# A macaron layer on eight cores: three accumulation banks, two norms transposed by DMA, a two-tap convolution, gates by exp and ln, and the first delta products one period earlier

## The chip, the cores and the metric

The program runs on the 8 cores of one Trainium2 chip (two dies, cores 0 to 3 and 4 to 7). Every core runs the same program on its own batch element, 8192 tokens of 1024 channels, and no core waits for another. The metric is the device time in microseconds (us) of the slowest core.

## The reference

Three residual blocks are computed one after the other: half a feed-forward block, a gated delta-rule attention, and the same half feed-forward block again. Each begins with a layer norm without learned weights.

```python
def _L0_ffn_ref(hidden_states, W, b, lora_down, lora_up, down_aux, up_aux):
    lilora_weight = up_aux @ (lora_up @ (lora_down @ down_aux))
    base = jnp.einsum('bsi,oi->bso', hidden_states, W) + b
    return base + jnp.einsum('bsi,oi->bso', hidden_states, lilora_weight)

# attention: 16 query heads, 4 key/value heads, 64 channels each
q = _short_conv(x @ Wq.T, cwq)            # causal, 4 taps per channel; k and v alike
beta = jax.nn.sigmoid(x @ Wbeta.T + b_beta)
g = jax.nn.silu(x @ Wgate.T)
gk = -jnp.exp(A_e) * jax.nn.softplus(gk_raw + dt_e)
q, k = _l2norm(q), _l2norm(k)
def step(S, inp):
    S = S * jnp.exp(gt)[..., None, None]
    kS = jnp.einsum('bhd,bhde->bhe', kt, S)
    S = S + bt[..., None, None] * (kt[..., :, None] * (vt - kS)[..., None, :])
    return (S, jnp.einsum('bhd,bhde->bhe', qt, S) * D ** (-0.5))
o = o * jax.lax.rsqrt(jnp.mean(o * o, axis=-1, keepdims=True) + 1e-05) * rms_w
y = (o * g).reshape(Bb, Tt, Cc) @ Wproj.T

x = x + 0.5 * _L0_ffn_ref(_layernorm(x), ...)
x = x + _L0_attn_ref(_layernorm(x), ...)
x = x + 0.5 * _L0_ffn_ref(_layernorm(x), ...)
```

## The kernel before

All weights stay in SBUF. The core's tokens are cut into 64 tiles of 128, and each tile keeps its residual stream in one of six buffers `xr`. A loop over *periods* p is written out by hand for each engine. In period p the engines work on five tiles at once: n1 = p+1 (first norm LN1, first feed-forward halves f10 and f11, second norm LN2 with its transposes), a = p (projections kv, q0, q1, g0, g1 and the convolutions ckv, cq0, cq1), q = p-1 (the delta products inside a chunk of 64 tokens and the six levels that invert a triangular matrix by squaring), s = p-2 (the recurrence over the two chunks, and the output norm) and w = p-3 (output projection wp0 and wp1, third norm LN3, last halves f20 and f21).

PE's work comes in two sizes. A dense group fills one PSUM bank of 512 columns: token-major (wp, f1, f2: 8 matmuls of 512 columns) or feature-major (kv, q, g: 32 matmuls of 128 columns) or a convolution (16 matmuls of 128 columns: 4 taps on each of 4 channel blocks, each tap a diagonal 128x128 matrix `dg`). The dense groups take turns on two banks D, in the order of the list `DENSE`; a group waits until the group two turns before it has been evicted by ACT or DVE. Between them stand small matmuls of the delta rule (64 columns mostly), named by their functions: `p_first`, `p_e0`, `p_level`, `p_wk`, `p_kq`, `s_first`, `s_second`. All layer norm outputs `hb` are transposed on PE through one further bank TR and evicted to `hT` by ACT (LN1, LN3; L765) or DVE (LN2; L747).

```python
for p in PERIODS:
    a, n1, q, s, w = p, p + 1, p - 1, p - 2, p - 3
    ...
    e.wait_ge(s_St, 5 * (q + 1))      # PE: p_wk, after the last level's DVE add
    p_wk(q)
```

The other engines follow the same periods in orders of their own. DVE adds D to `xr` (`residual`, L620), takes the statistics of the norms, multiplies gates and builds the state. ACT normalizes (L760), evicts projections and convolutions, copies the levels' `EE`, and takes one Tanh for each half of the gate (L783), since silu(x) is x times (1 + tanh(x/2)) halved. POOL computes the reciprocal roots of the norms by `pow`, adds the feed-forward bias to `xr` (L899), forms the decay masks (`Dm`, `bm`, `DbS`, L909 to L913), and evaluates softplus as a polynomial of 23 dependent steps on 128x4 numbers with a `drain` between them (L932 to L961). The head norms of the output come from POOL's `pow` on 16 columns (L986). SP issues the loads and stores of `xr` alone.

The places that the prediction speaks of: PE's end of a period (`p_wk` L394 to `f21`) and its begin (`p_first` L333 to L350, `kv` L301); the chain that LN1's statistics begin (DVE L614, POOL L890 to L894, L909 to L917, L932 to L965, L977, L986, L899, then DVE's `residual` of f10, which waits for L899); and ACT's end of a period (L865, L760, L783, L806 to L815).

Of the kernel before, what the change touches and what calls it, by code (L numbers as in the profile page):

```python
# [7 lines left out]
F32 = mybir.dt.float32  # L8
BF16 = mybir.dt.bfloat16
# [6 lines left out]
ATANH = [1.0 / 3, 1.0 / 5, 1.0 / 7, 1.0 / 9, 1.0 / 11, 1.0 / 13]  # L16
# [16 lines left out]
def host_constants():  # L33
# [15 lines left out]
    m["sel2"] = sel.astype(bf)  # L49
    cst = np.zeros((128, 8), np.float32)  # L50
# [3 lines left out]
    cst[:, 3:7] = -1.0  # L54
# [4 lines left out]
def host_layout(inputs, core):  # L59
# [19 lines left out]
    m["cw"] = np.ascontiguousarray(cw.reshape(12, 128, 4).transpose(1, 0, 2).reshape(128, 48))  # L79
# [6 lines left out]
def build_program(T=8192):  # L86
# [25 lines left out]
    with es:  # L112
# [17 lines left out]
        dg = sb("dg", [128, 48 * 128], BF16)  # L130
# [6 lines left out]
        sel2 = sb("sel2_s", [128, 2], BF16)  # L137
        cst = sb("cst_s", [128, 8], F32)
# [3 lines left out]
        rms4 = sb("rms4", [128, 1], F32)  # L142
        half16 = sb("half16", [128, 16], F32)
# [7 lines left out]
        raw = [sb(f"raw{i}", [128, 12, 131], BF16) for i in range(2)]  # L151
        kvc = [sb(f"kvc{i}", [128, 4, 128], BF16) for i in range(2)]
        qc = [sb(f"qc{i}", [128, 8, 128], BF16) for i in range(2)]
        qt = [sb(f"qt{i}", [128, 8, 128], BF16) for i in range(2)]
        gate = [sb(f"gate{i}", [128, 8, 128], BF16) for i in range(3)]
        th = [sb(f"th{i}", [128, 512], F32) for i in range(2)]
        attn = [sb(f"attn{i}", [128, 2, 2, 4, 64], BF16) for i in range(2)]
        z8 = sb("z8", [128, 8], F32)
        za = sb("za", [128, 4], F32)
        ey = sb("ey", [128, 4], F32)  # L160
        thb = sb("thb", [128, 4], F32)
        sp_ = [sb(f"sp{i}", [128, 4], F32) for i in range(6)]
# [8 lines left out]
        ssq = sb("ssq", [128, 20], F32)  # L171
        eGx = sb("eGx", [128, 8], F32)
        dec = [sb(f"dec{i}", [128, 2, 2], F32) for i in range(2)]
# [3 lines left out]
        sqq = [sb(f"sqq{i}", [128, 16], F32) for i in range(2)]  # L177
# [4 lines left out]
        EGb = sb("EGb", [128, 2, 128], BF16)  # L182
        kvt = sb("kvt", [128, 512], BF16)
# [11 lines left out]
        o2 = [sb(f"o2_{i}", [128, 512], BF16) for i in range(2)]  # L195
        tg = sb("tg", [128, 8, 128], BF16)
        vv = sb("vv", [128, 16], F32)
        cc = sb("cc", [128, 16], BF16)
# [6 lines left out]
        s_init, s_negA, s_lt, s_ltps, s_wf, s_dwps, s_dg, s_bias = [  # L205
            sem(n) for n in ("s_init", "s_negA", "s_lt", "s_ltps", "s_wf", "s_dwps", "s_dg", "s_bias")]
# [854 lines left out]
```

## Time and profile before

| | us |
|---|---|
| three runs | 2958.63, 2958.97, 3018.08 |
| median | 2958.97 |
| span of the profiled execution, slowest core | 2964.2 |
| the eight cores' spans in it | 2949.5 to 2964.2 |
| busy: PE, POOL, DVE, ACT | 2315.0, 1819.5, 1306.8, 1079.8 |

The profile shows one execution on its slowest core (core 2); its own time is taken as that span, since the first and the last instruction bound it, and it stands 5.2 us above the median of the runs. Below, times from the trace are counted from the span's start. A start-to-start difference of two neighbouring PE groups is what a group costs in a full row; the "busy" of a group also holds the pipeline's end, some 0.1 us that the next group covers.

### The profile page before, as it was taken

The numbers are of one execution on the slowest core, as the hardware profiler recorded it, in microseconds if no ns is written. First come the engines' busy times: TensorE is split into PE (matmuls) and PEld (weight loads), VectorE is DVE, ScalarE is ACT, GpSimd is POOL, SyncE is SP. The second block draws the span as 40 slices with busy tenths as digits, with TensorE's granted clock in tenths as the row PEclk, the third lists the DMA queues.
The fourth block names the chain that finished last, engine by engine and source line by source line (L and its number), as shares of the span: only waits on it lengthen the run. The fifth ranks groups of instructions, "written<-read, shape, count | busy, mean of one in ns | idle before, by whom it ended". The sixth has DMA issues, their size and how long they took to land.

```text
span 2964.2 us, 89496 instructions; the slowest of 8 cores (2949.5 to 2964.2 us)
## 1 busy us (share of the span) xinstructions
PE 2315.0 (78%) x33244; PEld 1686.5 (57%) x33556; DVE 1306.8 (44%) x2955; ACT 1079.8 (36%) x1986; POOL 1819.5 (61%) x3340
## 2 busy tenths in 40 slices
PE   1578787887887888788888878878878878878876
PEld 0455565665665555556655556656656556656553
DVE  2244444444444444444444444444444444444434
ACT  0233343343333333343343333333333334333331
POOL 0466666666666666666666665666665666666673
PEclk9889999898898898998899898888889899888998
DMA  9100000000000000000000000000000000000000
GB/s 177 37 2 26 21 30 29 17 30 30 16 31 30 16 31 30 16 30 30 16 30 30 16 30 30 19 28 30 20 27 31 20 27 30 23 23 30 23 9 29
DMA packets 27302, 85.44 MB, mean 29 GB/s; under 512 B 5098, under 2 KB 6122, under 8 KB 26880
## 3 DMA queue, kind: packets, MB, share of 16 engines
q1 hardware_dynamic: 21312, 72.04, 6.7%
q0 software_dynamic: 5568, 7.67, 1.8%
q8 instruction: 278, 4.55, 0.6%
q14 instruction: 144, 1.18, 0.1%
HBM read 53.80 MB, written 33.55 MB: 29 GB/s over the span
## 4 chain that ended last, share of the span: by engine, by line
PE 27%; POOLq 21%; issue 20%; POOL 18%; DVE 6%; DVEq 4%; DMA 2%; ACT 2%; ACTq 0%; SPq 0%
PE D L301 9%; PE D L293 8%; POOL xr L899 5%; POOL qt L977 4%; PE D L310 3%; DVE xr L620 3%; POOLq L943 3%; POOLq L893 3%; POOLq L945 3%; PE TR L317 2%; POOLq L935 2%; DMA xr<-ffn_WT 2%; POOLq L891 2%; PE O L555 2%; POOLq L933 2%
## 5 line engine op out<-in xcount | busy, mean ns | idle before, releaser
L620 DVE TENSOR_TENSOR xr<-xr,D 128x512 f32<-128x512 f32 x384 | 263.6, 687 | 745.1 <-POOL xr L899 470.8
L293 PE MATMUL D<-wf,hT 128*128 128x512 bf16 x1861 | 523.3, 424 | 26.2 <-issue 20.0
L890 POOL TENSOR_SCALAR rs<-mv 128x1 f32<-128x1 f32 x192 | 43.8, 228 | 771.1 <-DVE mv L614 766.0
L760 ACT ACTIVATE hb<-xr,rs 128x1024 bf16<-128x1024 f32 x192 | 238.2, 1240 | 406.1 <-POOL rs L894 400.1
L293 PEld LDWEIGHTS D<-wf,hT 128*128 128x128 bf16 x2048 | 197.8, 105 | 249.6 <-issue 95.4
L899 POOL TENSOR_TENSOR xr<-xr,biasb 128x1024 f32<-128x1024 f32 x128 | 300.7, 2349 | 3.2 <-ACT hb L760 3.1
L301 PE MATMUL D<-hT,wq 128*128 128x128 bf16 x4096 | 298.6, 240 | 0.0
L765 ACT ACTIVATE hT<-TR 128x1024 bf16<-128x1024 bf16 x128 | 131.1, 1024 | 432.9 <-PE TR L317 428.5
L301 PEld LDWEIGHTS D<-hT,wq 128*128 128x128 bf16 x4096 | 283.1, 110 | 0.2
L301 PE MATMUL D<-hT,wg 128*128 128x128 bf16 x4096 | 280.3, 233 | 0.0
L301 PEld LDWEIGHTS D<-hT,wg 128*128 128x128 bf16 x4096 | 264.4, 106 | 24.6 <-issue 9.2
L310 PE MATMUL D<-raw,dg 128*128 128x128 bf16 x3072 | 241.4, 240 | 5.4 <-DVE xr L620 5.4
L293 PE MATMUL D<-wp,og 128*128 128x512 bf16 x899 | 226.3, 394 | 23.0 <-issue 23.0
L384 PE MATMUL PP<-St,EE 64*64 64x64 bf16 x2560 | 98.2, 197 | 165.7 <-ACT EE L790 164.9
L794 ACT ACTIVATE EE<-PP 128x512 bf16<-128x512 f32 x256 | 152.9, 597 | 193.3 <-PE PP L373 164.0
L310 PEld LDWEIGHTS D<-raw,dg 128*128 128x128 bf16 x3072 | 212.6, 108 | 8.5 <-issue 5.9
L986 POOL TENSOR_TENSOR cc<-vv,half 128x16 bf16<-128x16 f32 x64 | 186.7, 2916 | 0.4 <-DVE vv L714 0.2
L384 PEld LDWEIGHTS PP<-St,EE 64*64 64x64 bf16 x2560 | 70.9, 113 | 194.7 <-issue 194.6
L625 DVE SCALAR_TENSOR_TENSOR gate<-th,D 128x512 bf16<-128x512 f32 x128 | 88.0, 687 | 210.2 <-ACT th L783 210.0
L783 ACT ACTIVATE th<-D 128x512 f32<-128x512 f32 x128 | 76.4, 597 | 281.0 <-PE D L301 281.0
L770 ACT ACTIVATE raw<-D 128x512 bf16<-128x512 f32 x192 | 113.4, 590 | 142.7 <-PE D L301 142.7
L323 PE MATMUL TR<-ident_s,kvc 128*128 128x128 bf16 x256 | 31.2, 260 | 168.7 <-DVE z L687 168.7
(161 smaller groups left out, 4687.0 us busy)
## 6 DMA issues: line engine op xcount, KB each, us to landing
xr<-x SPq DMA_DIRECT2D x64, 512.0 KB, 3.5
out<-xr SPq DMA_DIRECT2D x64, 512.0 KB, 2.7
xr<-ffn_WT SPq DMA_DIRECT2D x8, 512.0 KB, 8.5
wq<-wqT POOLq DMA_DIRECT2D x1, 2048.0 KB, 35.3
wg<-wgT POOLq DMA_DIRECT2D x1, 2048.0 KB, 50.3
wp<-wpT POOLq DMA_DIRECT2D x1, 2048.0 KB, 62.6
wkv<-wkvT POOLq DMA_DIRECT2D x1, 1024.0 KB, 20.6
biasb<-ffn_b SPq DMA_DIRECT2D x1, 512.0 KB, 6.2
```

What stands on the lines that cost most here:

```text
L293: i = e.matmul(out=D[b][:, :], lhsT=act_T[:, cb, :], rhs=w[:, cb * C + nh * 512: cb * C + (nh + 1) * 512], start=(cb == 0), stop=(cb == 7))
L301: i = e.matmul(out=D[b][:, blk * 128:(blk + 1) * 128], lhsT=w[:, cb * width + (first + blk) * 128: cb * width + (first + blk + 1) * 128], ...
L310: i = e.matmul(out=D[b][:, blk * 128:(blk + 1) * 128], lhsT=dg[:, ((first + blk) * 4 + j) * 128: ((first + blk) * 4 + j + 1) * 128], rhs=r ...
L384: i = e.matmul(out=PA[cr, h * 64:(h + 1) * 64], lhsT=ee[cr, 1, h, :], rhs=St[(k - 1) % 2][cr, h, :], start=True, stop=True)
L620: e.tensor_tensor(out=half, in0=half, in1=D[b][:, :], op=Alu.add).then_inc(s_dfree[b], 1)
L760: e.activation(out=hb[k][:, :], in_=xr[n % XB][:, :], func=Act.Identity, scale=rs[k][:, 1:2], bias=rs[k][:, 2:3]).then_inc(s_hb[k], 1)
L765: e.activation(out=hT[k][:, :, :], in_=TRb[:, :], func=Act.Copy).then_inc(s_hT[k], 1)
L770: e.activation(out=raw[n % 2][:, first:first + 4, 3:131], in_=D[b][:, :], func=Act.Copy)
L794: e.activation(out=EE[k % 2][:, :, :, :], in_=PB[:, :], func=Act.Copy).then_inc(s_EE, 1)
L899: e.tensor_tensor(out=xr[n % XB][:, :], in0=xr[n % XB][:, :], in1=biasb[:, :], op=Alu.add).then_inc(s_xb[k], 1)
L977: i = e.tensor_tensor(out=qt[q % 2][:, p2 * 4:(p2 + 1) * 4, :], in0=qc[q % 2][:, p2 * 4:(p2 + 1) * 4, :], in1=EGb[:, p2, :].unsqueeze(1).b ...
L986: e.tensor_tensor(out=cc[:, :], in0=vv[:, :], in1=half16[:, :], op=Alu.pow).then_inc(s_c, 1)
```

## The change

The kernel is rewritten around the same five tiles in flight. What changes:

1. Banks. TR is gone; the dense groups take turns on three banks D. LN2's transposes become a dense group `t2`, the small gate projection and the transposes of k write into the bank SB.
2. LN1 and LN3 are no longer transposed by PE. SP issues a `dma_start_transpose` from `hb` to `hT`, both in SBUF, one for each norm and tile; ACT's two evictions go.
3. Convolution. SP copies each evicted projection into `tapA` (channels 0 to 63 of a block) and `tapB` (channels 64 to 127), where partitions 64 to 127 hold the same channels one token later: four DMAs for each of kv, q0, q1 and tile. One matmul of 128 rows then takes two taps at once, with 64 output rows; two such halves stand side by side. The v half of kv is computed token-major, so that only k is transposed.
4. Gates. sigmoid(x) = exp(-ln(1 + exp(-x))) by Relu, Exp, Ln, Exp on ACT in place of Tanh; softplus and beta by Abs, Exp, Ln, Exp on ACT and two DVE operations in place of POOL's polynomial; the output norm by Ln and Exp on ACT in place of POOL's `pow`.
5. Head sums of q and of o are gathered into one strip of SB (`s_sums`), spread again by 8 matmuls (`s_spread`).
6. Order. `p_first` and its exponentials move from the begin of the next period to the end of the tile's own, ahead of f21; LN1's statistics and reciprocal root are taken one period ahead (m = p+2); f21's residual moves to the begin of the next period on DVE; all engines' lists are rewritten.

```diff
-        DENSE = [("kv", 0), ("q0", 0), ("wp0", -3), ("ckv", 0), ("wp1", -3), ("q1", 0), ("cq0", 0), ("f10", 1),
-                 ("f11", 1), ("cq1", 0), ("g0", 0), ("f20", -3), ("g1", 0), ("f21", -3)]
+        DENSE = [("kv", 0), ("q0", 0), ("wp0", -3), ("wp1", -3), ("ckv", 0), ("q1", 0), ("cq0", 0), ("f10", 1),
+                 ("f11", 1), ("cq1", 0), ("g0", 0), ("f20", -3), ("g1", 0), ("t2", 1), ("f21", -3)]
...
-                    for j in range(4):
-                        i = e.matmul(out=D[b][:, blk * 128:(blk + 1) * 128],
-                                     lhsT=dg[:, ((first + blk) * 4 + j) * 128: ((first + blk) * 4 + j + 1) * 128],
-                                     rhs=raw[n % 2][:, first + blk, j:j + 128], start=(j == 0), stop=(j == 3))
+                    for pair in range(2):
+                        for half, tap in enumerate((tapA, tapB)):
+                            i = e.matmul(out=D[b][half * 64:(half + 1) * 64, blk * 128:(blk + 1) * 128],
+                                         lhsT=dg[:, 4 * (first + blk) + 2 * half + pair, :],
+                                         rhs=tap[:, first + blk, 2 * pair:2 * pair + 128],
+                                         start=(pair == 0), stop=(pair == 1))
...
+            def s_sums(s):
+                for k, src in enumerate((q2, o2)):
+                    for b in range(2):
+                        for g in range(4):
+                            i = e.matmul(out=SB[32 * g:32 * (g + 1), 384:512], lhsT=gath[:, 32 * b:32 * (b + 1)],
+                                         rhs=src[:, 2 * g + b, :], start=(k == 0 and b == 0), stop=(k == 1 and b == 1))
...
-            def tanh_of(kind, n, nh):
+            def sigmoid_of(kind, n, nh):
...
-                e.activation(out=th[nh][:, :], in_=D[b][:, :], func=Act.Tanh, scale=0.5).then_inc(s_th, 1)
+                e.activation(out=sg[nh][:, :], in_=D[b][:, :], func=Act.Relu, bias=cst[:, 4:5])
+                e.drain()
+                e.activation(out=sg[nh][:, :], in_=sg[nh][:, :], func=Act.Exp, scale=-1.0, bias=cst[:, 4:5])
+                e.drain()
+                e.activation(out=sg[nh][:, :], in_=sg[nh][:, :], func=Act.Ln, bias=cst[:, 3:4])
+                e.drain()
+                e.activation(out=sg[nh][:, :], in_=sg[nh][:, :], func=Act.Exp, scale=-1.0).then_inc(s_sg, 1)
...
-                    e.tensor_tensor(out=r, in0=d, in1=cst[:, 3:7], op=Alu.pow)
...
-                    for co in (ATANH[3], ATANH[2], ATANH[1], ATANH[0], 1.0):
...
+                    e.tensor_tensor(out=gkf[:, :], in0=zs[:, 0:4], in1=bgrow[:, 8:12], op=Alu.mult)
...
+                for half, tap in enumerate((tapA, tapB)):
+                    hr = slice(half * 64, (half + 1) * 64)
+                    dst = tap[:, :, :].rearrange("q b t -> q (b t)")
+                    e.dma_start(out=dst[0:64, first:first + size],
+                                in_=src[hr, first:first + size]).then_inc(s_tap[kind], 16)
+                    e.dma_start(out=dst[64:128, first:first + size - 1],
+                                in_=src[hr, first + 1:first + size]).then_inc(s_tap[kind], 16)
...
+                    e.dma_start_transpose(out=hT["1"][:, :, :], in_=hb["1"][:, :]).then_inc(s_hT["1"], 16)
...
+                    e.dma_start_transpose(out=hT["3"][:, :, :], in_=hb["3"][:, :]).then_inc(s_hT["3"], 16)
```

SP's list in a period becomes: transpose of LN1, taps of kv, store of the finished tile, taps of q0, load of the next tile (which waits for that store), taps of q1, transpose of LN3.

On PE before, the stretch from `p_wk` to f20 in a full period reads so (hb and TR are LN3's transposes, raw and dg a convolution, cc the spread of the output norm, wg the gate projection, qc and kvc the query-key products, wf a feed-forward half):

```order
L394 MATMUL PP<-TT,eGK 64x64 x8
L317 MATMUL TR<-ident_s,hb 128x128 x8
L310 MATMUL D<-raw,dg 128x128 x16
L555 MATMUL O<-ident_s,cc 64x128 x16
L301 MATMUL D<-hT,wg 128x128 x32
L404 MATMUL PP<-qc,kvc 64x256 x8
L293 MATMUL D<-wf,hT 128x512 x8
```

The same stretch of PE in the changed kernel:

```order
L323 MATMUL D<-hT,wg 128x128 x32
L433 MATMUL PP<-TT,eGK 64x64 x8
L496 MATMUL O<-cc,spread_s 128x128 x8
L315 MATMUL D<-wf,hT 128x512 x8
L443 MATMUL PP<-qc,kvc 64x256 x8
```

The transposes are gone, the convolution has moved ahead of it, `p_wk` now follows the first gate half, and the query-key products follow f20.

On PE before, the begin of a period runs from the sums of q (sel and q, the end of `p_first`) to `p_e0` (id and EE):

```order
L350 MATMUL PP<-sel_s,q 128x2 x8
L413 MATMUL SB<-Vk,TT 64x64 x4
L417 MATMUL SB<-Sbd,nWk 64x128 x2
L421 MATMUL O<-qt,Sbd 128x256 x2
L457 MATMUL TR<-wbg,hT 128x8 x8
L301 MATMUL D<-hT,wkv 128x128 x32
L429 MATMUL SB<-U,Kd 64x64 x4
L435 MATMUL O<-attn,U 64x256 x4
L323 MATMUL TR<-ident_s,kvc 128x128 x4
L301 MATMUL D<-hT,wq 128x128 x32
L358 MATMUL PP<-id_s,EE 64x64 x8
```

In the changed kernel `p_first` ends a period (its last rows are the first seven here), f21 stands behind it, and the next period begins with wbg:

```order
L383 MATMUL PP<-Rh,triA_s 128x256
L384 MATMUL PP<-Rl,triA_s 128x256
L386 MATMUL PP<-sel_s,k 128x2 x2
L389 MATMUL PP<-gkh,triI_s 128x4
L389 MATMUL PP<-gkl,triI_s 128x4
L389 MATMUL PP<-gkh,triA_s 128x4
L389 MATMUL PP<-gkl,triA_s 128x4
L315 MATMUL D<-wf,hT 128x512 x8
L508 MATMUL SB<-wbg,hT 128x8 x8
L323 MATMUL D<-hT,wkv 128x128 x32
L397 MATMUL PP<-id_s,EE 64x64 x8
```

Between `p_first` and `p_e0` PE now has f21, wbg and kv, and nothing of the recurrence or of q0.

On ACT before, the end of a period and the begin of the next (hb2 is LN2, th the gate's tanh, Dx to EGb the exponentials that follow `p_first`, hb1 the next LN1):

```order
L760 ACTIVATE hb2<-xr0,rs2 128x1024
L783 ACTIVATE th0<-D0 128x512
L783 ACTIVATE th1<-D0 128x512
L806 ACTIVATE Dx<-PP 128x256
L812 ACTIVATE ssq<-PP,cst_s 128x20
L813 ACTIVATE eGx<-PP 128x8
L814 ACTIVATE dec1<-PP 128x4
L815 ACTIVATE EGb<-PP 128x256
L760 ACTIVATE hb1<-xr1,rs1 128x1024
```

The same place of ACT in the changed kernel (sg1 is the second gate half; the four operations of the first half stand directly ahead of this piece):

```order
L812 ACTIVATE hb2<-xr0,rs2 128x1024
L920 ACTIVATE nWk0<-PP 128x2x2x64
L925 ACTIVATE Dx<-PP 128x256
L932 ACTIVATE ssq<-PP,cst_s 128x4
L933 ACTIVATE EG1<-PP 128x264
L833 ACTIVATE sg1<-D0,cst_s 128x512
L835 ACTIVATE sg1<-sg1,cst_s 128x512
L837 ACTIVATE sg1<-sg1,cst_s 128x512
L839 ACTIVATE sg1<-sg1 128x512
L812 ACTIVATE hb1<-xr1,rs1 128x1024
```

The first gate half's four operations now stand ahead of LN2 and nWk, and the second half's behind the exponentials; DVE's list has that half's multiplication as the last of the period, ahead of rk2 and bb.

## Rows read from the trace of the kernel before

**Rows 1.** Head of the page.
```profile
span 2964.2 us, 89496 instructions; the slowest of 8 cores (2949.5 to 2964.2 us)
```
**Rows 2.** Timeline of DVE: start us, us, operation; LN2's copy of tiles 2 and 63.
```profile
164.52 0.68 DVE L747 COPY hT<-TR 128x1024 bf16<-128x1024 bf16 x1
...
2856.16 0.68 DVE L747 COPY hT<-TR 128x1024 bf16<-128x1024 bf16 x1
```
**Rows 3.** The chain that ended last, in order of time: start us, us, what.
```profile
1518.13 0.57 PE O L555 x16
...
1529.56 0.26 POOLq L891
...
1558.73 0.25 PE PP L394 x8
...
1573.52 0.26 POOLq L891
```
**Rows 4.** Timeline of PE, from `p_e0` to f10 of one period: start us, us, group.
```profile
1579.91 0.31 PE L358 MATMUL PP<-id_s,EE 64*64 64x64 bf16 x8
...
1582.94 1.07 PE L310 MATMUL D<-raw,dg 128*128 128x128 bf16 x16
...
1587.16 0.61 PE L317 MATMUL TR<-ident_s,hb 128*128 128x128 bf16 x8
1587.61 1.95 PE L301 MATMUL D<-hT,wq 128*128 128x128 bf16 x32
...
1589.98 0.57 PE L521 MATMUL SB<-sel_s,o 128*64 128x2 bf16 x16
...
1592.09 1.67 PE L293 MATMUL D<-wf,hT 128*128 128x512 bf16 x7 [0.16 <-issue]
```
**Rows 5.** Timeline of all engines, from the gate projection to the next period.
```profile
1562.71 1.24 ACT L760 ACTIVATE hb<-xr,rs 128x1024 bf16<-128x1024 f32 x1 [0.23 <-issue]
...
1564.49 0.41 PE L404 MATMUL PP<-qc,kvc 64*64 64x256 bf16 x8
...
1565.37 0.69 DVE L625 SCALAR_TENSOR_TENSOR gate<-th,D 128x512 bf16<-128x512 f32 x1 [1.61 <-ACT th L783]
...
1570.63 0.26 PE L333 MATMUL PP<-kvc 64*64 64x64 bf16 x8
...
1571.92 0.31 PE L413 MATMUL SB<-Vk,TT 64*64 64x64 bf16 x4
...
1572.31 0.28 ACT L812 ACTIVATE ssq<-PP,cst_s 128x20 f32<-128x20 f32 x1 [0.56 <-PE PP L350]
...
1572.60 0.40 ACT L815 ACTIVATE EGb<-PP 128x256 bf16<-128x256 f32 x1
...
1573.29 0.18 DVE L672 RECIPROCAL rk<-ssq 128x4 f32<-128x4 f32 x1
...
1573.61 0.16 DVE L675 TENSOR_TENSOR bb<-beta,rk 128x4 f32<-128x4 f32 x1
...
1575.53 0.61 POOL L911 TENSOR_TENSOR bm<-maskN_s,bb 128x256 f32<-128x256 f32 x1
...
1577.06 0.42 DVE L680 TENSOR_TENSOR EE<-PP,DbS 128x256 bf16<-128x256 f32 x1 [2.93 <-POOL DbS L913]
```
**Rows 6.** Stretches: length, busy us of each engine (count), PEclk, DMA share, GB/s.
```profile
1531.20:1533.80 2.60, 0.00 (x1) 0.00 (x0) 0.70 (x3) 1.66 (x3) 2.46 (x4) 1.00 0.63 205
...
1535.00:1538.00 3.00, 2.67 (x29) 2.16 (x27) 0.75 (x1) 1.37 (x3) 2.79 (x6) 0.52 0.00 0
...
1575.00:1577.80 2.80, 0.17 (x4) 0.02 (x1) 0.73 (x4) 1.76 (x3) 2.66 (x4) 1.00 0.50 187
...
1578.00:1594.00 16.00, 15.23 (x273) 11.25 (x273) 7.71 (x18) 7.97 (x15) 11.98 (x33) 1.00 0.01 3
```
**Rows 7.** Timeline of SP's queue during the setup: one small load of a series.
```profile
67.12 0.43 SPq L1018 DMA_DIRECT2D triI_s<-triI  x1
```
**Rows 8.** The page's DMA issues: count, KB each, median us from issue to landing.
```profile
xr<-x SPq DMA_DIRECT2D x64, 512.0 KB, 3.5
```

More of the change, by code:

```diff
@@ L49, in host_constants @@
     m["sel2"] = sel.astype(bf)
+    gather = np.zeros((128, 2, 32), np.float32)
+    for e in range(2):
+        for r in range(2):
+            gather[r * 64:(r + 1) * 64, e, 2 * e + r] = 1.0
+    m["gath"] = gather.reshape(128, 64).astype(bf)
+    spread = np.zeros((128, 4, 128), np.float32)
+    for half in range(2):
+        for b in range(4):
+            for r in range(2):
+                spread[64 * half + 32 * (b // 2) + 2 * (b % 2) + r, b, r * 64:(r + 1) * 64] = 1.0
+    m["spread"] = spread.reshape(128, 512).astype(bf)
     cst = np.zeros((128, 8), np.float32)
@@ L170, in build_program @@
         q2 = sb("q2", [128, 8, 128], BF16)
[L171 to L173 removed]
+        ssq = sb("ssq", [128, 4], F32)
+        EG = [sb(f"EG{i}", [128, 264], F32) for i in range(2)]
         rk2 = sb("rk2", [128, 4], F32)
@@ new lines, in conv_q, with conv_kv @@
+            def conv_q(kind, n, first):
+                b = open_group(kind, n)
+                conv_channels(b, range(4), first).then_inc(s_dfull[b], 1)
+            def conv_kv(n):
+                b = open_group("ckv", n)
+                conv_channels(b, range(2), 8)
+                for blk in range(2):
+                    for half, tap in enumerate((tapA, tapB)):
+                        for pair in range(2):
+                            h = 2 * blk + half
+                            i = e.matmul(out=D[b][:, 256 + h * 64:256 + (h + 1) * 64],
+                                         lhsT=tap[:, 10 + blk, 2 * pair:2 * pair + 128],
+                                         rhs=dg[:, 4 * (10 + blk) + 2 * half + pair, :],
+                                         start=(pair == 0), stop=(pair == 1))
@@ L438, in s_second, with s_spread @@
                 i.then_inc(s_o, 1)
+            def s_sums(s):
[4 more added lines that the diff above has]
+                                         rhs=src[:, 2 * g + b, :], start=(k == 0 and b == 0), stop=(k == 1 and b == 1))
+                i.then_inc(s_ss, 1)
+            def s_spread(s):
+                for b in range(4):
+                    for half in range(2):
+                        hr = slice(half * 64, (half + 1) * 64)
+                        i = e.matmul(out=O[half][:, b * 128:(b + 1) * 128], lhsT=spread[hr, b * 128:(b + 1) * 128],
+                                     rhs=cc[hr, :], start=True, stop=True)
+                i.then_inc(s_cb, 1)
@@ L671, in dve_program @@
                     e.wait_ge(s_beta, upto(q))
-                    e.reciprocal(out=rk2[:, :], in_=ssq[:, 0:4])
-                    e.tensor_scalar_mul(out=sqq[q % 2][:, :], in0=ssq[:, 4:20], scalar1=0.04096)
+                    e.reciprocal(out=rk2[:, :], in_=ssq[:, :])
                     e.drain()
                     e.tensor_tensor(out=bb[q % 2][:, :], in0=beta[:, :], in1=rk2[:, :], op=Alu.mult).then_inc(s_b, 1)
-                if live(s):
-                    u_of(s, 0)
+                if live(w - 1):
+                    residual("f21", w - 1, 1)
+                    e.drain().then_inc(s_x3, 1)
+                if live(a):
+                    e.wait_ge(s_bg, upto(a))
+                    e.wait_ge(s_zs, upto(a - 1))
+                    e.tensor_tensor(out=z8[:, :], in0=SB[:, 384:392], in1=bgrow[:, 0:8], op=Alu.add).then_inc(s_z, 1)
                 if live(q):
```

686 lines of the change are left out of this document (350 added, 336 removed).

## The prediction

> **What bounds the kernel now.** I read the head of the page first for the time to work against: a span of 2964.2 us [rows 1]. Then DVE's timeline for the period: LN2's copy of tile 2 begins at 164.52 and that of tile 63 at 2856.16 [rows 2], so 61 full periods take 2691.6 us, 44.12 us each; the rest, 272.6 us, is setup, the first two short periods and the emptying. Then the chain of waits for one period: it runs on POOL from LN1's root at 1529.56, through the decay masks, the softplus steps, the output norm's `pow` and the bias add, to DVE's residual of f10 and at last to PE's `p_wk` at 1558.73; PE then works off its second half, DVE takes f21 and the next LN1's statistics, and the same POOL operation stands again at 1573.52 [rows 3]. So 29.2 us of each 44 are a serial chain on POOL and DVE, and the last 14.8 are PE and DVE behind it. PE is full at other times: from `p_e0` at 1579.91 to the end of f10 at 1593.76 its groups follow one another without a hole [rows 4], with a granted clock of 1.00, the upper level of 2.4 GHz [rows 6].
>
> **What the change removes.** LN1's root is now taken a period ahead; the 23 softplus steps and the `pow` of the output norm leave POOL; its bias add for f10 stands early in the list. That breaks the chain: nothing on POOL waits for the period's own f21 any more. What is late next must be walked through on the new lists. I take a hand-over between engines at 0.1 us, an estimate: from POOL's bm to DVE's product behind it are 1.53 us, and two operations like bm's 0.61 leave 0.3 for a drain and a hand-over [rows 5].
>
> **PE's full stretch, `p_e0` to the end of g0.** Before, `p_e0` to the end of f10 is 13.85 us [rows 4]. The new list has the same groups there, less: one transposition of a norm (1587.16 to 1587.61, 0.45), the head sums by 16 tiny matmuls (about 0.5, the busy row 0.57), and half of the two convolutions. A convolution of 16 full matmuls shows 1.07 [rows 4]; 16 matmuls with 64 output rows and 128 columns show 0.57 [rows 3], so 0.5 each, 1.0 for two. That leaves 11.9. Added between these ends: q0 and g0 at 1.88 each (q1's 1.95, less some 0.07 of pipeline end that the next group covers), f11 at 1.67, the third convolution 0.57, the new `s_sums` 0.57 as 16 half-width matmuls, and the small groups of the first chunk, of level 5 and of the k transposes, together 1.5 (in the old stretch `p_e0`, wp0, level 0 and one such first group take 1579.91 to 1582.94, 3.03 in all, of which wp0 is 1.67). Sum 8.1, so the stretch is 20.0 us. I looked for a wait in it: the taps of kv and q0 have 4 us or more between the last issue and their use; those of q1 are tight (below); each level's `EE` comes back from ACT under a dense group. So no wait is counted inside.
>
> **From the end of g0 to the next `p_e0`.** Here ACT sets the time. Counted from the end of g0: 0.1, then the four operations of the first gate half. Each moves 512 columns; half of LN2's 1024-column row is 0.62 [rows 5], four are 2.5, and three drains between them about 0.1 each: 2.8, at 2.9. LN2, which stands behind them, 1.24, at 4.15. nWk, 256 columns like EGb, 0.40, at 4.55. kq, which PE holds back for nWk, 0.1 and 0.41, at 5.05; meanwhile PE has done `p_wk`, the spread and f20 (2.2 us) and stood for 2.4. Then on PE g1 1.88, t2 0.45, and `p_first` 1.0: before it is 1570.63 to 1571.92, 1.29 [rows 5], with the eight sums of q, some 0.3, that go. At 8.4 the products are there. DVE's four attn products lie beside g1 and t2. ACT: 0.1, ssq 0.28, EG 0.40 [rows 5], at 9.2; the second gate half 2.8, at 12.0. DVE: 0.1 and the gate 0.69, at 12.8, and only then rk2 and bb, 0.48 from 1573.29 to 1573.77, at 13.3; POOL's bm and DbS with DVE's start behind them 1575.53 to 1577.06, 1.53, and 0.1, at 14.9; the product 0.42 and 0.1 more: `p_e0` begins at 15.4 [rows 5]. PE's own work in that time is f21, the small gate projection and kv, 3.8 us of the last 7.0, and kv waits for the second gate half's bank until 12.9. So two holes remain in PE's period, 2.4 us ahead of kq and 2.5 ahead of kv, with half a microsecond before `p_e0`.
>
> **The clock.** After a hole of 2.6 us (1531.20 to 1533.80, PE busy 0.00) the granted clock is 0.52 from 1535 to 1538, the lower level of 1.2 GHz for almost all of it, in which 2.67 us of PE work does what 1.4 does at the upper [rows 6]. In the next period as long a hole (1575.00 to 1577.80, PE busy 0.17) leaves it at 1.00 from 1578 on [rows 6]. So such a hole costs between nothing and the half of some 3.4 us. The changed period has two holes of this size; I take one drop for the two, 1.7 us. The bounds are 0 and 3.4.
>
> **Transposes and taps by DMA.** No row shows a DMA inside SBUF, nor one that transposes. The nearest: SP is busy 0.43 us with a small DMA [rows 7], and 512 KB loaded from HBM land 3.5 us after issue [rows 8]. A transpose moves 256 KB. LN1's has a whole half period. LN3's begins when ACT has written hb3: LN3 stands behind cq0's eviction and the copy of k, which by the rows above end about 13 us after `p_e0`, so hb3 is there at 14.3, and f20 is due at 20.5. That is 6.2 us; and f20 may end 2.4 us late before kq suffers. So 8.7 us are free (with 0.1 of SP), the nearest row says 3.5 for twice the bytes, and I put it at nothing. The lower end is nothing too, since PE's saving is counted already; the upper end is the first rival. The taps of q1: raw is written 12.1 us after `p_e0`, four issues of 0.43 end at 14.0, the convolution is due at 17.3, so 3.3 us for the last landing, which is about what the rows show; late by 1.5 us at worst would cost that each period. I count nothing and keep it for the range.
>
> The Trainium skill speaks against this part of the change. "VectorE: DVE Perf Modes", section "The three transpose paths", puts a 128x128 bf16 transpose at 1309 ns by DMA and 390 ns by TensorE; eight in a row would be 10.5 us for a norm (an estimate from that page), which is past the 8.7. "Advanced Engine Details and Errata", section "X-Bar Transpose (TRN2)", says that such transposes are as fast as regular DMAs, by which the row's 3.5 us would hold. PE's eight in 0.45 us [rows 4] are far below the first page's 390 ns each, since they are pipelined, and its DMA figure may be a single one's latency too; no run so far shows it.
>
> **The sum.** 20.0 + 15.4 + 1.7 = 37.1 us a period, 7.0 less than 44.12. Over 61 periods that is 428 us: 2964.2 - 428 = 2536. The setup and the ends of the run I leave as they are: the two first periods have no full lists, and what the DMAs add there (3 us or so a step) the shorter `dg` step and the lighter POOL give back. The profiled span is 5.2 us above the median of the runs, so 2531 for the median. Faster by over 2% means below 2900, about what a measurement can tell.
>
> **Rivals.** *LN3's transpose is late.* Were its time d, every microsecond over 8.7 moves f20, kq and all behind it. With d = 10.5 the period is 38.9 and the time 2531 + 61 x 1.8 = 2641. For it: nothing in the trace prices such a DMA. Against: the 3.5 us of 512 KB.
>
> *Slower than before by the same wait.* It takes 7.0 us more than the free 8.7 to reach the old time, and 2% more at another 1.0: from d = 16.7 us the change is slower. With d = 20 the period is 48.4 and the time 2531 + 61 x 11.3 = 3220. For it only that the path is new on SP and that its source and target both lie in SBUF; against it, that d would have to be five times the row of twice the bytes.
>
> *More holes than walked.* Both holes bring a clock drop, 3.4 us, and the taps of q1 come 1.5 late: 1.7 + 1.5 = 3.2 more, 40.3 a period, 2726. For it: the first-half drops in the trace, and that a walk on one period's rows finds only the waits that it looks for. Against: PE's stretch is denser than before, and dense stretches hold 1.00 [rows 6].
>
> *No gain.* The chain that goes is replaced by one of equal length, if the gate halves took 6 us each in place of 2.8 (then 15.4 becomes 21.8): within 2%, 2900 to 3018. The table functions would have to be twice as slow as Identity over the same columns; nothing points to it.
>
> **How the numbers follow.** Forecast 0.58 (2531; its own range, clock drops of 0 to 3.4 us, 2428 to 2640); LN3's transpose late, but under 15 us, 0.17; more holes 0.16; no gain 0.04; slower 0.05. Faster 0.91, within 2% 0.04, slower 0.05. For eight in ten I go from 2430, no clock drop at all, to 2720, the third rival's time, and leave out the far end of the first.
>
> **What would show it.** In the new profile: POOL off the chain, no group with `pow` on 16 columns; a period of 35.4 to 39 between copies of LN2; PE's f20 waiting for hT3 or not; kq waiting for nWk by about 2.4 us, kv for DVE's gate by about 2.5; the convolution at about 0.57 for 16 matmuls; landings of the transposes under 8.7 us. A wait of PE for hT3, or for taps, that is the longest in the list would make the prediction wrong at the DMA step; a period near 44 with none of these would make the walk itself wrong.

## The result, and the profile after

The changed kernel takes 2531.66 us in the median (2530.47 to 2533.94) against 2958.8 us of the kernel before on the same chip: a ratio of 0.8551, 95% interval 0.8526 to 0.8576. The forecast was 2531. The profiled execution, by the head of its page and the chain's share by engine (before, by its page, POOL and its queue together held 39% of that chain):

```profile
span 2530.2 us, 85140 instructions; the slowest of 8 cores (2520.5 to 2530.2 us)
PE 2067.8 (82%) x31380; PEld 1462.7 (58%) x31380; DVE 1292.6 (51%) x2907; ACT 1234.3 (49%) x2306; POOL 1319.3 (52%) x1996
...
PE 68%; ACT 16%; issue 5%; DMA 3%; DVE 3%; ACTq 2%; DVEq 1%; POOLq 1%; POOL 1%; SPq 0%
```

The period, from DVE's timeline, is LN2's copy of tiles 2 and 63, the rows that answer to [rows 2] (L795 is now the line):

```profile
160.67 0.69 DVE L795 COPY hT<-D 128x1024 bf16<-128x1024 bf16 x1 [2.04 <-PE D L358]
...
2418.83 0.69 DVE L795 COPY hT<-D 128x1024 bf16<-128x1024 bf16 x1 [0.53 <-PE D L358]
```

That is 2258.16 us for 61 periods, 37.02 each, and 272.0 us for the rest (272.6 before). Now one period in which the granted clock stayed at its upper level. PE's timeline, start and us, from g0 of one period to g0 of the next, with kv of the period after it as the last row (27 of its 32 matmuls, where the view ends):

```profile
1558.77 1.96 PE L323 MATMUL D<-hT,wg 128*128 128x128 bf16 x32
...
1565.44 0.41 PE L443 MATMUL PP<-qc,kvc 64*64 64x256 bf16 x8 [1.90 <-ACT nWk L920]
...
1568.13 0.26 PE L375 MATMUL PP<-kvc 64*64 64x64 bf16 x8
...
1573.92 1.95 PE L323 MATMUL D<-hT,wkv 128*128 128x128 bf16 x32 [2.81 <-DVE gate L678]
1576.45 0.31 PE L397 MATMUL PP<-id_s,EE 64*64 64x64 bf16 x8 [0.59 <-DVE EE L732]
...
1594.48 1.96 PE L323 MATMUL D<-hT,wg 128*128 128x128 bf16 x32
...
1609.64 2.64 PE L323 MATMUL D<-hT,wkv 128*128 128x128 bf16 x27 [2.80 <-DVE gate L678]
```

From `p_e0` (L397, 1576.45) to the end of g0 (1596.44) are 20.0 us; from the end of the g0 before (1560.73) to `p_e0` are 15.7. The two holes stand where the walk put them: 1.90 ahead of kq (L443), 2.81 ahead of kv. What ends them, on the other engines in the same period, answers to [rows 5]:

```profile
1560.82 0.69 ACT L833 ACTIVATE sg<-D,cst_s 128x512 f32<-128x512 f32 x1 [0.36 <-PE D L323]
1561.59 0.72 ACT L835 ACTIVATE sg<-sg,cst_s 128x512 f32<-128x512 f32 x1
1562.38 0.72 ACT L837 ACTIVATE sg<-sg,cst_s 128x512 f32<-128x512 f32 x1
1563.16 0.63 ACT L839 ACTIVATE sg<-sg 128x512 f32<-128x512 f32 x1
1563.70 1.23 ACT L812 ACTIVATE hb<-xr,rs 128x1024 bf16<-128x1024 f32 x1
...
1564.83 0.36 ACT L920 ACTIVATE nWk<-PP 128x256 bf16<-128x256 f32 x1
...
1569.67 0.38 ACT L933 ACTIVATE EG<-PP 128x264 f32<-128x264 f32 x1
...
1573.08 0.69 DVE L678 TENSOR_TENSOR gate<-sg,D 128x512 bf16<-128x512 f32 x1 [4.09 <-ACT sg L839]
...
1574.24 0.61 POOL L968 TENSOR_TENSOR bm<-maskN_s,bb 128x256 f32<-128x256 f32 x1 [3.83 <-DVE bb L722]
1574.99 0.67 POOL L970 TENSOR_TENSOR DbS<-bm,Dm 128x256 f32<-128x256 f32 x1
...
1575.77 0.42 DVE L732 TENSOR_TENSOR EE<-PP,DbS 128x256 bf16<-128x256 f32 x1 [0.60 <-POOL DbS L970]
```

ACT does the first gate half (four operations, 1560.82 to 1563.79), LN2, then nWk, for which kq waits. After EG it does the second gate half; DVE's gate at 1573.08 frees the bank for kv. The windows of three stretches (length, busy us of PE, PEld, DVE, ACT, POOL, then the granted clock, as in [rows 6]) show `p_e0` to g0, then the hole ahead of the next kv, then the start of that kv:

```profile
1576.45:1596.44 19.99, 19.99 (x346) 13.71 (x346) 12.63 (x28) 10.08 (x22) 13.35 (x21) 1.00 0.45 110
1603.00:1609.60 6.60, 3.83 (x57) 2.53 (x54) 1.96 (x5) 4.47 (x8) 0.67 (x1) 1.00 0.00 1
1609.64:1612.30 2.66, 2.66 (x30) 2.66 (x31) 1.39 (x4) 0.12 (x1) 2.20 (x3) 0.59 0.70 56
```

PE has no idle time in its stretch. The hole of 2.81 us left the clock at 1.00 in one period, and the next, 2.80, brought it to 0.59, most of that stretch at the lower level of 1.2 GHz. The period shown, without such a drop, is 35.7 us, the mean 37.02: the clock takes about 1.3. The waits view from 1000 to 2000 us (us in total, times, longest), about 27 periods, confirms the two holes; no wait for `hT` is among PE's (over the whole run there are four, one of 18.0 us in the setup and 9.8 us in the emptying):

```profile
PE D L323 <- DVE gate L678: 75.7, 27, 2.8
...
PE PP L443 <- ACT nWk L920: 55.6, 27, 2.3
...
PE PP L397 <- DVE EE L732: 2.9, 5, 0.6
```

### The profile page after: what moved, and what is told of

It is laid out like the page before. It is cut to its first block, busy times and chain, and to the rows that moved or that the text cites. A ratio compares the mean times of both kernels' runs of the same rounds, so it can differ in the third digit from the quotient of the medians.

```text
span 2530.2 us, 85140 instructions; the slowest of 8 cores (2520.5 to 2530.2 us)
## 1 busy us (share of the span) xinstructions
PE 2067.8 (82%) x31380; PEld 1462.7 (58%) x31380; DVE 1292.6 (51%) x2907; ACT 1234.3 (49%) x2306; POOL 1319.3 (52%) x1996
## 2 busy tenths in 40 slices
DMA packets 224180, 170.38 MB, mean 67 GB/s; under 512 B 152714, under 2 KB 203018, under 8 KB 223776
## 4 chain that ended last, share of the span: by engine, by line
PE 68%; ACT 16%; issue 5%; DMA 3%; DVE 3%; ACTq 2%; DVEq 1%; POOLq 1%; POOL 1%; SPq 0%
PE D L323 27%; PE D L315 18%; ACT sg L835 4%; ACT sg L837 4%; PE D L332 4%; ACT hb L812 3%; DMA xr<-ffn_WT 2%; PE PP L408 2%; PE PP L412 2%; PE PP L423 2%; ACT sg L833 2%; ACT sg L839 2%; ACTq L834 2%; DVE gate L678 1%; PE O L465 1%
## 5 line engine op out<-in xcount | busy, mean ns | idle before, releaser
L315 PE MATMUL D<-wf,hT 128*128 128x512 bf16 x2048 | 493.5, 385 | 27.8 <-DMA hT<-hb 27.8
L323 PE MATMUL D<-hT,wkv 128*128 128x128 bf16 x2048 | 183.5, 271 | 168.3 <-DVE gate L678 168.3
L678 DVE TENSOR_TENSOR gate<-sg,D 128x512 bf16<-128x512 f32 x128 | 88.0, 687 | 387.4 <-ACT sg L839 387.4
L323 PEld LDWEIGHTS D<-hT,wkv 128*128 128x128 bf16 x2048 | 169.6, 125 | 172.1 <-issue 172.1
L323 PEld LDWEIGHTS D<-hT,wq 128*128 128x128 bf16 x4096 | 256.2, 104 | 5.2
L966 POOL TENSOR_TENSOR Dm<-Dx,maskI_s 128x256 bf16<-128x256 bf16 x64 | 42.9, 671 | 307.3 <-ACT Dx L925 307.3
L671 DVE BATCH_NORM_STATS2 st<-xr 128x6 f32<-128x512 f32 x256 | 177.7, 694 | 24.0 <-issue 0.9
L968 POOL TENSOR_TENSOR bm<-maskN_s,bb 128x256 f32<-128x256 f32 x64 | 39.2, 613 | 245.4 <-DVE bb L722 245.4
L315 PEld LDWEIGHTS D<-wp,og 128*128 128x128 bf16 x1024 | 95.1, 98 | 106.6 <-issue 14.2
L1008 POOL TENSOR_TENSOR qt<-qc,EG 128x512 bf16<-128x512 bf16 x128 | 146.4, 1166 | 0.0
## 6 DMA issues: line engine op xcount, KB each, us to landing
tapA<-raw SPq DMA_DIRECT2D x192, 65.5 KB, 1.9
tapB<-raw SPq DMA_DIRECT2D x192, 65.5 KB, 2.1
```

Source lines behind the costliest of these rows:

```text
L315: i = e.matmul(out=D[b][:, :], lhsT=act_T[:, cb, :], rhs=w[:, cb * C + nh * 512: cb * C + (nh + 1) * 512], start=(cb == 0), stop=(cb == 7))
L323: i = e.matmul(out=D[b][:, blk * 128:(blk + 1) * 128], lhsT=w[:, cb * width + (first + blk) * 128: cb * width + (first + blk + 1) * 128], ...
L671: e.bn_stats(out=st[k][:, nh * 6:(nh + 1) * 6], in_=xr[n % XB][:, nh * 512:(nh + 1) * 512])
L678: e.tensor_tensor(out=gate[n % 2][:, nh * 4:(nh + 1) * 4, :], in0=sg[nh][:, :], in1=D[b][:, :], op=Alu.mult).then_inc(s_dfree[b], 1)
L1008: i = e.tensor_tensor(out=qt[q % 2][:, p2 * 4:(p2 + 1) * 4, :], in0=qc[q % 2][:, p2 * 4:(p2 + 1) * 4, :], in1=EG[q % 2][:, p2 * 128:(p2 + ...
```

## The experiments

Theory: before, the chain on POOL set the period; after, ACT's order sets it between g0 and `p_e0`, and the two holes also lower the clock. Rivals: the gain comes from PE's lighter list; the DMA transposes or POOL still bind. Each kernel ran beside the kernel before on one chip, and ratios are to that. Where a gain or loss is split below, "clock" is the difference of PE's busy time in the pages, divided by 61: where the matmuls are the same, their busy time grows only where the clock falls.

### Moving the second gate half on ACT

```diff
                 if live(a):
+                    sigmoid_of("g1", a, 1)
                     e.wait_ge(s_pa, upto(a))
...
-                    sigmoid_of("g1", a, 1)
```

> The changed kernel with one ACT move: the second gate half's four operations (Relu, Exp, Ln, Exp) stand ahead of Dx, ssq and EG in place of behind them. Theory (ACT's order sets the time from g0's end to the next p_e0): kv's bank comes free at 10.6 us after g0 in place of 12.9, p_e0 at 13.4 in place of 15.4, so 2.0 us a period less, 122 over 61 periods: about 2410, down to 2350 if the hole ahead of kv and with it a clock drop go. Rival (PE, busy for 82% of the span, is the bound and its holes lie beside other work): within 1% of the changed kernel's 2532.

Measured 2348.41 us, ratio 0.7916 (0.7894 to 0.7938), the low end of what the theory allowed. In its waits view the hole ahead of kv is 0.7 us a period, that ahead of kq stays:

```profile
PE PP L443 <- ACT nWk L920: 59.8, 29, 2.4
...
PE D L323 <- DVE gate L678: 20.2, 29, 0.7
```

The gain is 3.0 us a period; PE's busy time falls from 2067.8 to 1987.2 us, so 1.3 of it is clock.

### Moving nWk ahead of the first gate half

```diff
+                if live(q):
+                    e.wait_ge(s_wk, upto(q))
+                    e.activation(out=nWk[q % 2][:, :, :, :].rearrange("m p c i -> m c p i"), in_=PPr[:, :, 0:128],
+                                 func=Act.Copy, scale=-1.0).then_inc(s_nWk, 1)
                 if live(a):
                     sigmoid_of("g0", a, 0)
...
-                if live(q):
-                    e.wait_ge(s_wk, upto(q))
-                    e.activation(out=nWk[q % 2][:, :, :, :].rearrange("m p c i -> m c p i"), in_=PPr[:, :, 0:128],
-                                 func=Act.Copy, scale=-1.0).then_inc(s_nWk, 1)
```

> The changed kernel with the other ACT move: nWk is copied ahead of the first gate half's operations, so that kq needn't wait for them and for LN2. Theory (ACT's order): kq begins at 2.2 us after g0's end in place of 4.6, all behind it 2.0 us earlier (t2 still waits for LN2): about 2410, the hole ahead of kv stays. Rival (PE is the bound): within 1% of 2532.

Measured 2566.75 us, ratio 0.865 (0.8624 to 0.8675): slower than the changed kernel, a miss. DVE's timeline and PE's of one period show why:

```profile
1434.10 0.69 DVE L678 TENSOR_TENSOR gate<-sg,D 128x512 bf16<-128x512 f32 x1 [2.50 <-ACT sg L839]
1434.70 1.28 DVE L784 TENSOR_TENSOR og<-O,tg 128x512 bf16<-128x512 f32 x2
1435.90 0.67 DVE L666 TENSOR_TENSOR xr<-xr,D 128x512 f32<-128x512 f32 x1
1436.49 1.41 DVE L711 TENSOR_TENSOR attn<-PP,Dm 128x256 bf16<-128x256 f32 x4
```

```profile
1432.73 0.41 PE L443 MATMUL PP<-qc,kvc 64*64 64x256 bf16 x8
...
1438.26 0.32 PE L375 MATMUL PP<-kvc 64*64 64x64 bf16 x8 [2.35 <-DVE attn L711]
```

kq ran without a hole, and its product was there by 1433.2. But DVE takes its attn products behind the gate of g0, og and f20's residual, and the gate half now ended later on ACT. So the hole came back 2.35 us long ahead of `p_first` (L375), which overwrites what attn reads. The holes fell by 0.9 us a period (by its waits view 61.2 and 41.2 us in 26 periods, 2.35 and 1.6 each, in place of 2.06 and 2.80) while PE's busy time rose by 1.6 (2162.9 us): the net of 0.6 is the loss. Fewer idle microseconds so went with a lower clock; why the clock lost more here is not shown.

### Both on ACT

> Both ACT moves. Theory (ACT's order): p_e0 11.1 us after g0's end in place of 15.4, 4.3 us a period less, 262 over 61: about 2270, and down to 2165 if the clock drops go with the holes. Both moves add up since they shorten the same chain at two places. Rival (PE is the bound): within 1% of 2532. Second rival (only one of the two holes counts): no better than the better of the two single moves.

Measured 2347.98 us, ratio 0.7915 (0.7892 to 0.7937), the same as with the gate half alone: a miss for the theory, and the number of the second rival. Its reason was another, though: PE's idle time is 0.9 us a period less than with the gate half alone, but its busy time (2040.8 us) is 0.9 more. The waits view has the same row again, which named the next test:

```profile
PE PP L375 <- DVE attn L711: 70.0, 30, 2.3
```

### nWk and DVE's attn together

As the run with nWk alone, and on DVE:

```diff
+                if live(q):
+                    attn_of(q, 0)
+                    attn_of(q, 1)
                 if live(a):
                     gate_half("g0", a, 0)
...
-                if live(q):
-                    attn_of(q, 0)
-                    attn_of(q, 1)
```

> The changed kernel with nWk ahead of the sigmoid of g0 on ACT, and the four attn products ahead of the gate of g0 on DVE. Theory: the run with nWk alone moved missed its gain because attn stood behind the later gate on DVE; with both moved, everything from kq on comes 2.05 us earlier: 2532 - 61 x 2.05 = 2407 us, lower if the hole's clock drop goes too (down to 2340). Rival: the hole ahead of kq was hidden anyway, and the run stays at 2530 to 2570 us.

Measured 2357.25 us, ratio 0.7947 (0.7919 to 0.7975): 2.9 us a period less than the changed kernel, 1.2 of it clock (busy 1992.3). The same move of nWk that lost before now gains, so DVE's order was the cause of the miss.

### All three moves

> The changed kernel with three reorderings: on ACT nWk ahead of the sigmoid of g0, and the sigmoid of g1 ahead of Dx, ssq and EG; on DVE the four attn products ahead of the gate of g0. Theory: what held the run with the two ACT reorderings at 2348 us was p_first's wait of 2.3 us for the attn products, which stand on DVE behind the gate of g0 and og; with them ahead, p_first starts 2.3 us earlier, of which 1.65 pass on (ACT's Dx then waits for the sigmoid of g1): 2348 - 61 x 1.65 = 2247 us, down to 2200 if the clock holds. Rival: the wait for attn only hid another one of equal length (Dx behind ACT's sigmoid of g1): 2330 to 2350 us.

Measured 2175.17 us, ratio 0.734 (0.7315 to 0.7365), below the expected range. This beats both kernels: 356.5 us less than the changed one, 5.84 a period, which is the sum of the two single gains (3.0 and 2.9). PE's busy time is 1949.8, so 1.9 of the 5.84 are clock. In its page and its waits view PE is nearly full, and the longest wait of PE, 0.7 us a period, is for DVE's first product ahead of `p_e0`:

```profile
PE 1949.8 (90%) x31380; PEld 1347.1 (62%) x31380; DVE 1335.5 (61%) x2907; ACT 1231.7 (57%) x2306; POOL 1320.6 (61%) x1996
```

```profile
PE PP L397 <- DVE EE L732: 21.8, 32, 1.1
```

### A gate of one operation

The last three operations of the sigmoid are left out.

> The changed kernel with each gate half a single Relu in place of Relu, Exp, Ln and Exp; it leaves out the sigmoid itself. Theory: both holes (ahead of kq and ahead of kv) are ACT's sigmoid, 2.26 us less each; kq comes 2.1 us earlier and kv 2.5: 2532 - 61 x 4.6 = 2251 us, down to 2150 with the clock. Rival: only one of the holes counts, and the other gives its time back: 2390 to 2420 us.

Measured 2207.66 us, ratio 0.7446 (0.7425 to 0.7468). Both holes shrink, to 0.4 and 0.5 us a period in its waits view, so ACT's gate operations make most of both; reordering alone gives slightly more than leaving three of them out.

### LN3's transpose made late

```diff
+                    for r in range(3):
+                        e.dma_start_transpose(out=hTx[:, :, :], in_=hb["3"][:, :]).then_inc(s_extra, 16)
+                        e.wait_ge(s_extra, 16 * (3 * w + r + 1))
                     e.dma_start_transpose(out=hT["3"][:, :, :], in_=hb["3"][:, :]).then_inc(s_hT["3"], 16)
```

> The changed kernel with LN3's transposition preceded by three more of the same source into a spare tile, each waited for, so that hT3 lands after about 4 x 3.1 = 12.4 us and more in place of 3.1. Theory (8.7 us of slack, then one for one): 3.7 us a period more, up to 5 with the issue time between them, 226 to 305 over 61: 2757 to 2837. Rival (the wait for hT3 has no slack, it bounds already): 9.3 a period, 3100. Second rival (no effect, f20 has far more room): 2532.

Measured 3019.68 us, ratio 1.0194 (1.0144 to 1.0244): 8.0 us a period, more than expected. SP's timeline of one period, then PE's and the wait over the 1000 us:

```profile
1209.62 7.63 SPq L1108 DMA_TRANSPOSE hTx<-hb  x3
1219.18 1.22 SPq L1110 DMA_TRANSPOSE hT<-hb  x1
```

```profile
1222.54 3.57 PE L317 MATMUL D<-wf,hT 128*128 128x512 bf16 x8 [7.45 <-DMA hT<-hb]
```

```profile
PE D L317 <- DMA hT<-hb: 179.8, 23, 8.8
```

Three transposes in a row take 9.56 us, 3.2 each, so d is about 13.0 from 1209.5 on. f20, due 5.6 us after hb3, began 7.45 late. The hole ahead of kq goes with it, 2.1, so 5.3 to 5.8 net; PE's busy time rises by 1.8 a period (f20 itself 3.57 us for 1.90). That makes 7.1 to 7.6. The period itself agrees: LN2's copies of tiles 2 and 63 begin at 163.72 and 2871.72 in this run, 44.39 a period and 7.4 more than 37.02; the other 38 us of the 488 lie in the setup and the emptying.

### The kernel before with less on POOL

```diff
-                    d, r, y, y2, pl, gx = [t[:, :] for t in sp_]
...
+                    e.tensor_scalar(out=pl, in0=z8[:, 0:4], scalar1=0.0, scalar2=1.0, op0=Alu.max, op1=Alu.mult)
```

> The kernel before, with the softplus steps of the decay on POOL replaced by one max operation; so it leaves the softplus out, all else is computed. Theory: what bound the kernel before is the serial chain on POOL, and this takes most of POOL's 29 us out of it until the next thing on the chain, the output norm's pow, which then waits for the sums of squares from PE; I work out about 2.7 us a period less, 61 x 2.7 = 165, some 2795 us (2740 to 2850). Rival: the kernel before was in truth bound by PE's amount of work (PE busy 2315 us of 2964), and the gain of the change came from fewer matmuls; then this moves the time by less than 1% (2930 to 2990).

This leaves out the softplus. Measured 2733.12 us, ratio 0.9174 (0.9104 to 0.9245), more gained than expected. The next one also leaves out the root of the output norm:

```diff
-                e.tensor_tensor(out=cc[:, :], in0=vv[:, :], in1=half16[:, :], op=Alu.pow)
+                e.tensor_tensor(out=cc[:, :], in0=vv[:, :], in1=half16[:, :], op=Alu.mult)
```

> As the run without softplus, and the pow of the output norm on POOL is a multiplication as well; so it leaves out the softplus and the root of the output norm. Theory: POOL's chain is cut twice and the period falls by some 5.3 us to about 39 us: about 2640 us (2560 to 2720), so most of what the whole change gains comes from what it takes off POOL. Rival (PE's work bounds): less than 1% (2930 to 2990).

Measured 2536.42 us, ratio 0.8521 (0.8466 to 0.8577), again less than expected and equal to the whole change. The rival, a gain from PE's lighter list, is not needed: with the old convolutions, transposes and sums on PE, shortening POOL's chain alone reaches the same time. The equality is in part chance, since PE's busy time is 2184.4 us here and 2067.8 in the changed kernel, and its idle time about as much shorter; what the lighter list alone would do to the kernel before was not run. The chain's share by engine in that run:

```profile
PE 72%; issue 8%; DVE 6%; POOLq 4%; POOL 3%; DMA 3%; DVEq 2%; ACT 1%; SPq 0%; ACTq 0%
```

### More on POOL after the change

```diff
                     e.wait_ge(s_zs, upto(a))
+                    for r in range(10):
+                        e.tensor_tensor(out=zx[:, :], in0=zs[:, 0:4], in1=zs[:, 0:4], op=Alu.mult)
+                        e.drain()
+                        e.tensor_scalar(out=zy[:, :], in0=zx[:, :], scalar1=0.5, scalar2=None, op0=Alu.add)
+                        e.drain()
                     e.wait_ge(s_pb, upto(a - 1))
```

> The changed kernel, with 20 dependent small POOL steps with drains (about 7.2 us) put where the softplus steps stood in POOL's list; the result is the same. Theory: after the change POOL has slack there, and the period is set by PE's stretch and by ACT between g0 and p_e0; then this costs 0 to 0.5 us a period: 2532 to 2562 us. Rival: POOL's chain is still near the bound, so that most of the 7.2 us returns each period: 2800 to 2970 us.

Measured 2980.54 us, ratio 1.0034 (1.0003 to 1.0065): the theory fell, by the two profiled spans 7.33 us a period came back for 7.33 us of steps. That reads like a bound on POOL, but its trace shows something else. In the changed kernel POOL stands idle behind that place for 2.89 us ahead of Sdec (the state times its decay), and then 0.22 ahead of the next norm's root; ACT's copy of k waits for POOL's Vk, and PE's state product of the second chunk for the copy; it begins 0.4 after the copy's end (1218.17 and 1217.75). The 0.5 that the next expectation counts besides is POOL's wait for zs, DVE's last softplus operation; it stands ahead of the steps and is still there with them (0.44). A row of the changed kernel's POOL, then PE's waits in the run with 20 steps:

```profile
1211.72 0.40 POOL L992 TENSOR_TENSOR Sdec<-S,EG 128x128 f32<-128x128 f32 x1 [2.89 <-DVE S L699]
```

```profile
PE SB L475 <- ACT kt L901: 80.3, 22, 4.0
```

So there are some 3.5 us of slack, and what goes past it becomes a new hole in the middle of PE's full stretch, 3.65 us a period. The other half is clock: PE's busy time is 2288.2, 3.6 a period more. 3.65 and 3.6 make 7.3; that this equals the steps' length would then be chance. If so, a piece shorter than the slack must cost nothing, where a bound on POOL would return all of it:

> The changed kernel with 8 dependent small POOL steps (2.9 us by the 7.33 us that 20 of them took) at the place where the run with 20 had them. Theory: POOL's list has 3.4 us of idle time behind that place (0.5 and 2.9 us before Sdec), the 20 steps used it up and the rest held PE back for 3.65 us a period and cost as much again in clock; then 8 steps fit: 2532 to 2562 us. Rival: POOL's list is the bound and every microsecond on it returns in the period: 2532 + 61 x 2.9 = 2709 us.

Measured 2540.78 us, ratio 0.8544 (0.8476 to 0.8611). It fits, and little more would: POOL's hole ahead of that Sdec is used up, and PE waits for the copy once.

```profile
POOL Sdec L999 <- DVE S L701: 1.4, 6, 0.4
...
PE SB L475 <- ACT kt L901: 0.4, 1, 0.4
```

### The convolutions issued twice

```diff
-                    for pair in range(2):
+                    for pair in (0, 1, 0, 1):
```

> The changed kernel with every half matmul of the three convolutions issued twice (40 more half-height matmuls of 128 columns a period, about 1.43 us of PE by the profile's row of 0.57 for 16); the result is the same. Theory: the convolutions stand in PE's full stretch, so each microsecond counts: 2532 + 61 x 1.43 = 2619 us (2590 to 2640). Rival: PE's stretch in truth has holes that take it up (waits for taps or for ACT): 2525 to 2550 us.

Measured 2584.25 us, ratio 0.8681 (0.8622 to 0.8739): 0.86 us a period, between the theory's 1.43 and nothing. Part of the miss is the price. PE's timeline of one convolution of 32 half matmuls, first and last:

```profile
1205.59 0.24 PE L332 MATMUL D<-tapA,dg 128*64 128x128 bf16 x1
...
1206.46 0.22 PE L332 MATMUL D<-tapB,dg 128*64 128x128 bf16 x1
```

31 steps in 0.87 us are 0.028 each; the row of 0.57 for 16 also holds the pipeline's end, once. 40 more are 1.1 us. PE's busy time is only 0.75 a period more (2113.3 us), so the other 0.4 came back as clock (0.941 granted in the mean on each die, 0.933 and 0.932 in the changed kernel), while PE's idle time is the same (465.7 and 462.4 us). The rival's waits did not take it up, and that PE's stretch is on the path stands.

## Why the prediction came out, step by step

**The chain that goes.** Right: POOL leaves the chain, and the two runs on the kernel before show that this alone is enough for a gain of this size. The rule that nothing on POOL waits for the period's own f21 was right too; what the prediction did not work out is how little slack is left on POOL, some 3.5 us.

**PE's full stretch.** 20.0 predicted, 20.0 measured, without a wait in it. Two terms in it were off and cancelled: f11 takes 1.84 from start to start (1591.49 to 1593.33) for the 1.67 of a row that holds seven of its eight matmuls, and `s_sums` 0.34 (1594.14 to 1594.48) for 0.57. The convolution was right: q1's takes 0.57 from its first matmul (1593.57) to the sums.

**From g0 to `p_e0`.** 15.4 predicted, 15.7 in a period without a drop. nWk's end, `p_first`, EG, bb and DbS are each within 0.2 of the walk: a gate half is 2.97 in place of 2.8, but rk2 and bb behind the second take 0.32 in place of 0.48, and DVE's product begins at 15.0 where the walk has 14.9. The rest of the 0.3 is the hand-over behind it: 0.26 from its end to `p_e0`, for 0.1 in the sum. The holes are 2.06 and 2.80 in the mean for 2.4 and 2.5.

**The clock.** 1.7 predicted as one drop for the two holes, 1.3 measured as the mean less a period without a drop. Against the run with all three moves PE's busy time is 1.9 a period more, so two readings give 1.3 and 1.9. That 1.3 made up for the 0.3 above is luck, and why the sum came so close: 37.1 and 37.02.

**Transposes and taps.** The term of zero was right: in the full periods no wait of PE for `hT` or taps counts. The trace prices them (median us to landing, in the page's DMA issues):

```profile
xr<-x SPq DMA_DIRECT2D x64, 512.0 KB, 3.9
out<-xr SPq DMA_DIRECT2D x64, 512.0 KB, 3.0
...
tapB<-raw SPq DMA_DIRECT2D x192, 65.5 KB, 2.1
...
hT<-hb SPq DMA_TRANSPOSE x128, 3.1
```

Of the two rules of the Trainium skill that were weighed, the trace bears out the one of "Advanced Engine Details and Errata", section "X-Bar Transpose (TRN2)", that these transposes are as fast as regular DMAs: 3.1 us for 256 KB stand between the 2.1 of a tap's 65.5 KB and the 3.0 and 3.9 of 512 KB. The reading of the Trainium skill's "VectorE: DVE Perf Modes", section "The three transpose paths", by which eight blocks would be 10.5 us, does not hold here: the eight go as one DMA. The term that was mis-sized is the free time of LN3's transpose. 8.7 us were given; the traces show 5.6 from hb3 to f20 and 2.1 ahead of kq, 7.7, and what goes past it also costs clock, which the first two rivals left out. The second rival set the point of break-even at d = 15.7; at d = 13.0 the kernel was already 1.9% slower than before.

**The rivals.** Neither the late transpose nor more holes came: the holes are the two that were walked. "No gain" needed gate halves of 6 us; they take 3.0.

**What the prediction did not see.** The change gave away what its lighter list won. PE's busy time fell by 247 us against the kernel before (somewhat more in truth, since that page has 33244 matmuls for 33556 weight loads). Yet the old list with the two cuts on POOL takes as long: beside it PE is at least 117 us less busy and about as much more idle. The idle time is two holes of 4.86 us a period, 296 us, out of the order on ACT and DVE alone. Three moves without any change of the arithmetic give them back, and the clock with them.

## What to carry to other kernels

When a chain is cut, walk the lists of the engines that take its place, and put what another engine waits for ahead of long operations that nobody awaits yet; here three such moves were worth 356 us, beside the 427 of the whole rewrite. Move the whole path at once: with nWk ahead on ACT and attn still behind on DVE the hole only changed its place. A loss in a period splits into PE's waits and the growth of PE's busy time, and the second part can be as large as the first.

## What the runs showed of the hardware

A hole's price in clock varies for equal holes: 2.81 us ahead of kv left the clock at 1.00 in one period, and 2.80 brought 0.59 in the next. Over the run kv took from 1.95 to 3.57 us behind sixty holes of 2.80 or 2.81. As a sum the price was 1.9 beside 3.9 us of idle time a period between the changed kernel and the one with three moves, and 3.6 beside 3.65 in the run with 20 POOL steps; with nWk moved alone PE's holes fell by 0.9 and its busy time rose by 1.6. The length of the holes alone does not give the price.

A transposing DMA of a 128x1024 bf16 tile inside SBUF lands 3.1 us after issue, and three that wait for one another take 3.2 each. It holds SP for 1.23 us in most issues (2.5 at the longest), a tap for 0.46 to 0.60. The packets rose from 27302 to 224180, and the loads of x landed at 3.9 us in place of 3.5 [rows 8], with nothing waiting for them.
